# A share of the maximum tiles moved from VectorE to a ScalarE copy and a GpSimd running maximum, in an attention and expert kernel

## The diff under test

In query blocks 4 to 7, some maximum tiles below the diagonal are no longer reduced by VectorE: one of the eight tiles of a key block, in two of every three key blocks for q = 6 and 7 and in one of three for q = 4 and 5. This makes 2, 2, 4 and 5 tiles per unit, 52 in all. ScalarE copies such a tile from PSUM to SBUF, the first of a unit into `most`, the others into `lifted`. GpSimd folds each `lifted` into `most` by three operations (subtract, clamp from below at 0, add), and at the end folds the halves of `most` on each other by the same three. VectorE then reduces what is left (512 elements per partition) before it finishes the unit, and sets unused places of the maxima to a very low number. GpSimd's order of work now follows `walk`; the three steps of a weight slab are issued at different points of the following unit, and blank rows are written in pieces of 5 tiles instead of 6.

```diff
-    BLANK_TILES = 6
+    BLANK_TILES = 5
...
+def by_pool(n):
+    u, i, (kk, t, pr) = MAX_TILES[n]
+    q = UNIT_ORDER[u][0]
+    return 4 <= q > kk and (t, pr) == (1, 0) and (kk % 3 < 2 if q >= 6 else kk % 3 == 0)
+MERGE = 3
...
@@ GpSimd
+            def larger(x, y, done):
+                for i in range(MERGE):
+                    ge(pool, s["merged"], done + i)
+                    if i == 0:
+                        pool.tensor_tensor(x, x, y, ALU.subtract).then_inc(s["merged"], 1)
+                    elif i == 1:
+                        pool.tensor_scalar(x, x, -LOWEST, 0.0, ALU.min, ALU.max).then_inc(s["merged"], 1)
+                    else:
+                        pool.tensor_tensor(x, x, y, ALU.add).then_inc(s["merged"], 1)
+            def merge(n):
+                u = MAX_TILES[n][0]
+                tiles = pooled_in(u)
+                k = tiles.index(n)
+                done = merges_to(u) + MERGE * max(0, k - 1)
+                pool.wait_ge(s["copied"], pooled_to(n) + 1)
+                if k:
+                    larger(most, lifted, done)
+                    done += MERGE
+                if n == tiles[-1]:
+                    larger(most[:, :, 0:CHUNK // 2], most[:, :, CHUNK // 2:CHUNK], done)
...
-            for u, (q, g) in enumerate(UNIT_ORDER):
...
+            def between(u, i):
+                slab = u - 1 - FIRST_SLAB
+                if 0 <= slab < len(SLABS):
+                    if i == 0:
+                        if slab + 1 < len(SLABS):
+                            load_slab(slab + 1)
+                        scale_slab(slab)
+                    elif i == 3:
+                        high_of_slab(slab)
+                    elif i == 5:
+                        low_of_slab(slab)
+                if i == 2:
+                    done, now = (max(0, v) * BLANKS // (UNITS - 6) for v in (u - 5, u - 4))
+                    blanks(min(done, BLANKS), min(now, BLANKS))
+            for what, which in walk():
+                if what == "max":
+                    if by_pool(which):
+                        merge(which)
+                elif what == "scores":
+                    u, i, half = which
+                    q, g = UNIT_ORDER[u]
+                    if (i, half) == (0, 0):
+                        unit_begins(u)
+                    if i >= TPC * q:
+                        causal(u, i, half)
+                    if half:
+                        between(u, i)
...
@@ ScalarE
+            def lift_tile(n):
+                u, slot = MAX_TILES[n][0], tile_slot[n]
+                k = pooled_in(u).index(n)
+                act.wait_ge(s["tile"], n + 1)
+                if k:
+                    ge(act, s["merged"], merges_to(u) + MERGE * (k - 1))
+                else:
+                    ge(act, s["drawn"], units_pooled_to(u))
+                act.copy((lifted if k else most), R[:, 2 * slot:2 * slot + 2, :]).then_inc(s["copied"], 1)
...
@@ VectorE
             def finish(u):
                 q, g = UNIT_ORDER[u]
-                dve.wait_ge(s["read"], TILES_BEFORE[u + 1])
+                dve.wait_ge(s["read"], TILES_BEFORE[u + 1] - pooled_to(TILES_BEFORE[u + 1]))
+                if pooled_in(u):
+                    dve.wait_ge(s["merged"], merges_to(u + 1))
+                    dve.tensor_reduce(mx[:, u % 2, 0].rearrange("p (b a t) -> p b a t", b=2, a=2)[:, :, 0, 1],
+                                      most[:, :, 0:CHUNK // 2], AX.X, ALU.max).then_inc(s["drawn"], 1)
...
-                    read(which)
+                    if not by_pool(which):
+                        read(which)
...
@@ TensorE
-                take(slot, s["read"], n + 1)
+                if by_pool(n):
+                    take(slot, s["copied"], pooled_to(n) + 1)
+                else:
+                    take(slot, s["read"], n + 1 - pooled_to(n))
```

More of the change, by code:

```diff
@@ L43 @@
 MASKED = -1e30
+LOWEST = -3e38
 QK_SCALE = 64.0
@@ L669, with pooled_to, pooled_in, merges_to @@
 MAX_TILES = [(u, i, what) for u, (q, g) in enumerate(UNIT_ORDER) for i, what in enumerate(max_tiles(q))]
+def by_pool(n):
[3 more added lines that the diff above has]
+MERGE = 3
+POOLED = [n for n in range(len(MAX_TILES)) if by_pool(n)]
+def pooled_to(end):
+    return sum(n < end for n in POOLED)
+def pooled_in(u):
+    return [n for n in POOLED if MAX_TILES[n][0] == u]
+def merges_to(u):
+    return MERGE * sum(len(pooled_in(v)) for v in range(u))
+def pooled_rows(q):
+    return {what[0] for _, _, what in (MAX_TILES[n] for n in POOLED if UNIT_ORDER[MAX_TILES[n][0]][0] == q)}
+def void_rows(u):
+    q, g = UNIT_ORDER[u]
+    return sorted(pooled_rows(q) - pooled_rows(q - 1) - {0}) if g < 2 else []
+def voids_to(u):
+    return sum(len(void_rows(v)) for v in range(u))
+def units_pooled_to(u):
+    return sum(bool(pooled_in(v)) for v in range(u))
 Z_COLS = HEADS * CHUNK // P
@@ L793, in attention_phase @@
         oS = m.sb("oS", [P, 2, DH, CHUNK], F16)
+        spare = BLANK + 2 * SLAB + DH * D
+        most = oS[:, :, :, :].rearrange("p a h n -> p (a h n)").bitcast(F32).rearrange("p (a n) -> p a n", a=2)
+        lifted = early[:, spare:spare + 2 * CHUNK].rearrange("p (a n) -> p a n", a=2)
         cut = [0]
@@ L830, in attention_phase @@
             "consts tri none wo_whole wo_scaled wo_high wo_low recip oH oL grid tiles d e weights h_ready in_a in_b u2_a u2_b oN proj a st mv passed var sd rs hg h tr hT gate c1 c2 total counted "
-            "landed setup o_zero scores exp values tile read top neg negT causal "
+            "landed setup copied merged drawn void o_zero scores exp values tile read top neg negT causal "
             "shift shift_a shift_b o o_a o_b z rz rz_out blank scaled high low").split()}
@@ L1019, in _, with causal @@
             pool.memset(blank[:, :, :, D + 1:D + 2], -1.0).then_inc(s["blank"], 1)
-            def causal(u):
-                q, g = UNIT_ORDER[u]
[L1023 to L1029, removed]
+            def larger(x, y, done):
[18 more added lines that the diff above has]
+                    larger(most[:, :, 0:CHUNK // 2], most[:, :, CHUNK // 2:CHUNK], done)
+            def causal(u, i, half):
+                q, g = UNIT_ORDER[u]
+                j = i - TPC * q
+                n = 2 * step_of(u, i) + half
+                square = Pt[:, n % P_SLOTS, :, j * P:(j + 1) * P]
+                pool.wait_ge(s["exp"], n + 1)
+                pool.affine_select(out=square, in_=square, compare_op=ALU.is_ge, fill=0.0, base=0,
+                                   pattern=[[0, 2], [1, P]], channel_multiplier=-1).then_inc(s["causal"], 1)
             def load_slab(i):
@@ L1035, in load_slab, with scale_slab @@
                                expert_weights(w1, w2, e, k)).then_inc(slab_in[i % 2], 16)
-            def split_slab(i):
+            def scale_slab(i):
                 b = i % 2
@@ L1040, in split_slab, with high_of_slab @@
                 pool.tensor_scalar(whole[:, b, :], whole[:, b, :], W_SCALE, None, ALU.mult).then_inc(s["scaled"], 1)
+            def high_of_slab(i):
+                b = i % 2
                 pool.wait_ge(s["scaled"], i + 1)
@@ L1043, in split_slab, with low_of_slab @@
                 pool.tensor_copy(parts[:, 0, :], whole[:, b, :]).then_inc(s["high"], 1)
+            def low_of_slab(i):
+                b = i % 2
                 pool.wait_ge(s["high"], i + 1)
@@ L1066, in open_h @@
                 pool.wait_ge(s["wo_low"], 1)
+                pool.wait_ge(s["merged"], merges_to(UNITS))
                 pool.memset(h[:, :, D + 2:ROW], 0.0).then_inc(s["h_ready"], 1)
@@ L1086, in split_wo, with unit_begins @@
                 pool.tensor_tensor(wo[:, 1], whole_wo, wo[:, 0], ALU.subtract).then_inc(s["wo_low"], 1)
-            for u, (q, g) in enumerate(UNIT_ORDER):
+            def unit_begins(u):
+                q, g = UNIT_ORDER[u]
                 if u == SPLIT_WO:
@@ L1161, in _ @@
                         out(u - 1)
+                elif what == "max":
+                    if by_pool(which):
+                        lift_tile(which)
                 elif what == "turn":
@@ L1183, in read @@
                     dve.wait_ge(s["top"], u - 1)
+                if i == 0:
+                    for r in void_rows(u):
+                        dve.memset(mx[:, u % 2, r].rearrange("p (b a t) -> p b a t", b=2, a=2)[:, :, 0, 1],
+                                   LOWEST).then_inc(s["void"], 1)
                 if pr is None:
@@ L1195, in finish @@
                 q, g = UNIT_ORDER[u]
-                dve.wait_ge(s["read"], TILES_BEFORE[u + 1])
+                dve.wait_ge(s["read"], TILES_BEFORE[u + 1] - pooled_to(TILES_BEFORE[u + 1]))
[3 more added lines that the diff above has]
+                                      most[:, :, 0:CHUNK // 2], AX.X, ALU.max).then_inc(s["drawn"], 1)
+                    dve.wait_ge(s["drawn"], units_pooled_to(u + 1))
+                    ge(dve, s["void"], voids_to(u + 1))
```

## The program it belongs to

```python
q, k, v = (to_heads(q), to_heads(k), to_heads(v))
scores = jnp.einsum('bhqd,bhkd->bhqk', q, k) / jnp.sqrt(jnp.float32(hd))
causal = jnp.tril(jnp.ones((s, s), bool))
scores = jnp.where(causal, scores, jnp.finfo(scores.dtype).min)
attn = jax.nn.softmax(scores, axis=-1)
o = jnp.einsum('bhqk,bhkd->bhqd', attn, v)
...
topv, topi = jax.lax.top_k(probs, K)
...
h1 = jax.nn.gelu(jnp.einsum('bsd,edf->ebsf', h, w1) + bb1[:, None, None, :])
y = jnp.einsum('ebsf,efd->ebsd', h1, w2) + bb2[:, None, None, :]
```

## Where the time went without the edit

| what | value |
|---|---|
| time, median of 3 | 2413.66 us (2413.65 to 2413.88) |
| profiled execution: time / span | 2413.84 us / 2411.8 us |
| granted TensorE clock, mean | 0.935 |
| TensorE matmul busy | 2129.9 us, 88% |
| VectorE busy | 1851.5 us, 77% |
| ScalarE busy | 1500.0 us, 62% |
| GpSimd busy | 614.6 us, 25% |

### Its profile

The page is one execution under the profiler, slowest core; times in us unless marked ns, Lnnn a source line. Parts: engine busy times, 40 slices in busy tenths (PEclk is TensorE's granted clock), DMA queues, the critical chain, the costliest instruction groups (busy, mean ns, idle before and its releaser), DMA issues. The chain is left out here.

```text
span 2411.8 us, 50710 instructions
## 1 busy us (share of the span) xinstructions
PE 2129.9 (88%) x19205; PEld 955.5 (40%) x19206; DVE 1851.5 (77%) x2517; ACT 1500.0 (62%) x2105; POOL 614.6 (25%) x745
## 2 busy tenths in 40 slices
PE   7999789999999999999999999999885699999940
PEld 3555322222222222222222222222343589999940
DVE  8877568888899899989999998998774445454546
ACT  5655446676777777777777877788564233333327
POOL 1000023363533533322200000000154333333321
PEclk9999879999999999999999999999887799999975
DMA  3127322335233224111300000001345411111145
GB/s 99 62 81 158 116 47 98 75 129 132 85 110 87 85 96 100 67 65 53 83 31 25 7 17 30 31 17 59 101 155 192 169 47 53 44 53 45 44 153 79
DMA packets 99807, 191.60 MB, mean 79 GB/s; under 512 B 11777, under 2 KB 67588, under 8 KB 97440
## 3 DMA queue, kind: packets, MB, share of 16 engines
q1 hardware_dynamic: 70944, 91.11, 14.2%
q0 software_dynamic: 28672, 97.84, 12.6%
HBM read 87.15 MB, written 101.44 MB: 78 GB/s over the span
## 5 line engine op out<-in xcount | busy, mean ns | idle before, releaser
L1128 ACT ACTIVATE k_raw<-a_R 128x1024 f32<-128x1024 f32 (+3 forms) x1152 | 1089.4, 953 | 402.2 <-PE a_R L1384 375.2
L1191 DVE TENSOR_REDUCE a_mx<-a_R 128x2 f32<-128x1024 f32 (+1 forms) x1024 | 1188.3, 1204 | 116.6 <-PE a_R L1400 62.2
L1429 PE MATMUL a_O<-k_raw 128*17 128x256 f32 (+4 forms) x8960 | 698.9, 385 | 26.8 <-ACT k_raw L1128 17.7
L1400 PE MATMUL a_R<-k_raw,k_ring 48*128 48x512 f16 (+3 forms) x2304 | 437.7, 377 | 54.6 <-DVE a_mx L1191 12.3
L1384 PE MATMUL a_R<-k_ring,k_raw 49*128 49x512 f16 (+3 forms) x2304 | 439.5, 378 | 23.2 <-DVE a_mx L1191 16.2
L1028 POOL TENSOR_SCALAR_AFFINE_SELECT k_raw<-k_raw 128x256 f32<-128x256 f32 x256 | 103.9, 406 | 1029.7 <-ACT k_raw L1128 1027.8
L1384 PEld LDWEIGHTS a_R<-k_ring,k_raw 49*128 49x128 f16 x2304 | 111.5, 93 | 495.4 <-issue 243.0
L1620 ACT ACTIVATE k_ring<-e_H,k_tri 128x256 f32<-128x256 f32 x312 | 130.6, 470 | 264.5 <-PE e_H L1672 264.5
L1429 PEld LDWEIGHTS a_O<-k_raw 128*17 128x17 f32 x8960 | 152.2, 96 | 292.9 <-issue 229.6
L1672 PE MATMUL e_H<-e_xT,k_raw 128*128 128x256 f16 x1872 | 211.7, 273 | 0.0
L1688 PE MATMUL e_Y<-k_raw,k_ring 128*128 x1872 | 210.6, 273 | 0.0
(11 more groups left out here) (225 smaller groups left out, 1602.8 us busy)
## 6 DMA issues: line engine op xcount, KB each, us to landing
places_d<-k_h POOLq DMA_DIRECT2D x45, 780.0 KB, 6.4
k_h<-in_w POOLq DMA_DIRECT2D x16, 1024.0 KB, 6.5
wt_d<-a_parts POOLq DMA_DIRECT2D x16, 1024.0 KB, 4.4
k_raw<-wt_d SPq DMA_DIRECT2D x16, 1024.0 KB
e_x<-places_d SPq DMA_DIRECT2D x39, 260.0 KB, 2.8
qk_d<-k_ring SPq DMA_DIRECT2D x8, 1024.0 KB, 4.5
k_ring<-qk_d SPq DMA_DIRECT2D x48, 128.0 KB, 5.3
k_raw<-qk_d SPq DMA_DIRECT2D x48, 128.0 KB, 8.7
```

Source lines behind the costliest of these rows:

```text
L1128: act.activation(Pt[:, n % P_SLOTS, :, c0:], R[:, 2 * slot:2 * slot + 2, c0:], ACT.Exp, scale=HD ** -0.5 / (QK_SCALE * QK_SCALE)).then_inc ...
L1191: dve.tensor_reduce(row.rearrange("p (b a t) -> p b a t", b=2, a=2)[:, :, pr, t], R[:, 2 * slot:2 * slot + 2, 0:width], AX.X, ALU.max).the ...
L1400: mm = pe.matmul(R[:, 2 * slot + b, at:at + width], queries(q)[rows, pair, t * P:(t + 1) * P], Kt[rows, kk, pair, 0:width], start=True, st ...
L1429: mm = pe.matmul(O[h * VW:h * VW + HD + 1, cols], V[:, kk * TPC + j, g * GROUP + h, :], Pt[:, (2 * step + h // 2) % P_SLOTS, h % 2, cols], ...
```

## Timing with the edit

The kernel now needs 1.5% more time.

The kernel took 2448.52 us (2446.5 to 2450.04) against 2413.68 us (2413.65 to 2413.88) before: 34.8 us more, ratio 1.0147, 95% interval 1.0132 to 1.0162.

What follows compares the result with a forecast made beforehand. VectorE was taken to set the pace, only just, in the last four query blocks; 16 us lost to copies plus 11 us for the additional reduction made 27 us, hence 2441 us, range 2408 to 2464.

Steps and rivals of the forecast that it cites:

- 16 us for ScalarE's copies: Between two exponentials: a copy makes a later maximum tile 0.6 us late; less 0.32 returned, about 0.3 us per tile.
- 11 us for VectorE's additional reduction: In 16 units: VectorE's extra reduction, half of 1.22 us plus some overhead, adds an estimated 0.7 us each.
- VectorE sets the pace, but only just: Last four query blocks: two reductions of 1.22 us fill the 2.45 us pair; ScalarE has about 0.2 us spare per half.
- A tile that vanishes altogether returns 0.32 us: Where a scores half has no maximum tile after it, the pair of halves takes 2.13 us instead of 2.45.
- GpSimd's folds fit: Before a unit's end: 10.2 us of folding mostly fits into 14.7 us for q = 4 and 7; few stalls at block changes.

## Looking back

### Why the prediction was right, and which steps of it were not

The prediction was 2441 us in a range of 2408 to 2464, slower with a chance of 0.74; the kernel took 2448.52 us, 34.8 us more than before. It was added up from 16 us for ScalarE's copies and 11 us for VectorE's additional reduction.

**The main cause, as forecast, is ScalarE's copy between two exponentials.** In the steady stretch of a unit, away from its change to the next, a copy pushes the next exponential back, and the next maximum tile waits on TensorE for the place in the ring that this exponential frees (0.54 us in the copy traced). Each copy so costs 0.44 to 0.48 us. Only 36 of the 52 copies stand there, which makes about 17 us. The first copy of each of the 16 units falls into the change from one unit to the next, where it costs nothing: with the copies alone, without GpSimd's folds and the additional reduction, that change took 8.14 us in a unit of block 4, against 8.19 before and 8.15 with the tiles read by nobody. That kernel took 2437.94 us, 24.0 us over before, but its five executions run from 2425 to 2441 us and go with the granted clock (0.936 to 0.929), so that total is no sharper than the 17 us from the traces. With copies of half the length (0.58 us instead of 1.01 us) the kernel took 2415.84 us against 2414.57 us before, an interval of the ratio that includes 1. So in the steady stretch a copy costs what it occupies beyond ScalarE's idle 0.33 us per pair of exponentials.

**The second cause, also as forecast, is VectorE's additional reduction.** The prediction put it at 0.7 us in each of 16 units, 11 us. It takes 0.69 us, and the change between units in block 4 grew from 8.19 to 8.80 us with it. The trace shows the way: the reduction stands ahead of the next tiles in VectorE's queue, the next scores half waits for a place in the ring that VectorE has yet to free, and the next exponential starts 1.72 us after the one before it instead of 1.02. The change is 0.4 to 0.6 us longer in the eleven places inside a block where the granted clock was full in both traces, and 0.3 to 0.5 us in two of the four changes into a larger block (the other two ran at lower clocks); by estimate this makes about 8 us for the 16 units. No run took away this reduction alone, so this share is read from traces and from the copies without it.

**"VectorE sets the pace, but only just" was wrong for the steady stretch.** With the 52 tiles read by nobody, 63 us less for VectorE, the kernel took 2413.22 us, the same as before within 5 us. With 352 tiles unread, 429 us less, it took 2400.26 us, and in the steady stretch a pair of scores halves still needed 2.45 us while VectorE idled half of the time. What sets the pace there is a loop through the ring of three places: maximum tile, values, scores half, exponential, and again a maximum tile in the place that the exponential frees. Its steps add up to 0.32 + 0.56 + 0.49 + 1.08 = 2.45 us. VectorE was 92% busy (221.95 of 240 us in the blocks 6 and 7) beside the loop, not in it. The Trainium skill, in "Perfetto Trace Analysis", section "Identifying the Most-Contended Engine", takes the engine with the highest occupancy as the one to optimise first (TensorE it judges by other measures than busy time); these runs differ from it, as relieving VectorE of 429 us returned 14.

**"A tile that vanishes altogether returns 0.32 us" was mis-attributed.** The stretch that it was read from left out TensorE's matmul of the tile too, and 0.32 us is that matmul's step in the loop. With the matmul kept and only the reduction gone, the return is 0.

**That the copies came out at 16 us was luck.** The prediction took 0.6 us less 0.32 us, 0.3 us, for each of 52 tiles. Measured are 0.47 us, with nothing returned, for 36 of them. The copy fills 0.79 us between its neighbours and not 1.02, and 0.33 us of that was idle and not 0.4. A price that was too low and a number that was too high nearly cancelled.

**GpSimd's folds fit, except once.** They take 5.75 us instead of the estimated 6.8 us, and in eleven units VectorE waited 0.4 us in all ahead of the reduction that needs them. In the walk of the unit before the last, however, no tiles of a further unit follow, so the last pooled tile comes later, nearer to the diagonal, and its fold stands ahead of the masks. TensorE waits 2.86 us for these and then runs at a granted clock of 0.72 for 10 us. With that one tile reduced by VectorE again the walk took 88.21 instead of 93.77 us and the kernel 2440.88 us. About 5 us of this are the fold and 0.5 the copy; the medians say 7.6 us, with intervals of the two ratios that overlap. The prediction had left such stalls to its range.

The new order of GpSimd's work, taken alone, left the time where it was (2413.98 against 2413.91 us). So by estimate 17 us are the copies, 8 us the additional reduction and 5 us the one fold. Some 5 us remain; they lie in single walks whose granted clock differs between the two traces, and were not followed further.

### What to carry to other kernels

An engine that is 92% busy need not set the pace: follow one period from instruction to instruction until it closes, and see which engines are in that loop. Work given to an engine in the loop is free only up to the idle time it has in one period (0.33 us here), and what lies above is paid in full, each time. The loop of the steady stretch does not hold at its ends: at the change of units the same copy was free, and a reduction of 0.69 us on VectorE, which had time to spare elsewhere, cost 0.5 to 0.6 us. When a stretch without some work is taken as its price, look at what else is missing there.

### What the runs showed of the hardware that was not expected

GpSimd's one-input operation with two steps (minimum and maximum with constants, in place) on 128 x 1024 elements takes 1.04 us, while its multiplication of 128 x 2048 weights by a constant takes 5.38 us, 2.7 us for as many elements. The two-input subtraction and addition take 2.35 us, 1.9 times the 1.22 us of VectorE's two-input operation on 128 x 1024 elements elsewhere in this kernel. The Trainium skill, "GPSIMD Engine Reference", section "Engine selection", gives two-input operations as about twice as slow as on VectorE and one-input ones as roughly at line rate: the trace agrees for the first and for the clamp, not for the multiplication.
